# One decoder layer on one core: GpSimd's weight remainder one block later, token tiles prepared two steps ahead

## The chip, the core and the metric

The kernel runs on one core of a Trainium2 chip. The metric is the device time of one launch in microseconds (us), the median of several runs. Names of engines in the rows: PE is TensorE's matmul, PEld its weight load, DVE is VectorE, ACT is ScalarE, POOL is GpSimd, SP is SyncE; a trailing q (SPq, POOLq) is an engine's queue, which issues DMAs and waits.

## The reference, cut to what matters

The layer takes x of shape (4, 1024, 512): a normalisation, attention with 16 query and 8 key heads in which each head keeps the 409 keys that a router picked, an output projection and a residual sum, then a normalisation and a feed-forward part with a shared expert for every token and 64 routed experts of at most 128 tokens each.

```python
def _layernorm(x, axis=-1, eps=1e-05):
    m = jnp.mean(x, axis=axis, keepdims=True)
    v = jnp.var(x, axis=axis, keepdims=True)
    return (x - m) / jnp.sqrt(v + eps)

x = x + attention(_layernorm(x), Wq, bq, Wk, bk, Wv, bv, Wo, bo, Wr, br)
# feed-forward on xf = _layernorm(x), as 4096 tokens of 512
logits = xf @ gate_w.T                       # 64 experts, 6 chosen for a token
h = silu(einsum('ecd,eid->eci', xe, w1)) * einsum('ecd,eid->eci', xe, w3)
ye = einsum('eci,edi->ecd', h, w2)           # routed experts
z = (silu(xf @ sw1.T) * (xf @ sw3.T)) @ sw2.T  # shared expert
x = x + routed_sum + z
```

All of it is float32. The kernel gets that precision from TensorE's faster float32r format by splitting an operand into a high part (the rounded copy, made by ACT) and a low part (the remainder, raw minus high, made by DVE or GpSimd). A product is then three matmuls: high by high, high by low, low by high.

## The kernel before

Five stages follow one another, each a block in which every engine has a program of its own and semaphores order them. The change touches the first stage and the last.

**First stage**, `normalise_and_route` (L127): the 4096 tokens in 8 blocks n of 512, each as 4 slices of 128 tokens. DVE takes means and variances (`take_stats`, L221 and L224), ACT takes the root (L262), DVE's `invert` takes the reciprocal (L228) and right after it the offset, minus mean times reciprocal, a scalar_tensor_tensor of 128x4 (L230). ACT normalises three slices with that offset (L268), GpSimd the fourth with the reciprocal and the mean alone (`normalise_last`, L200). PE turns the block (`turn`, L320), ACT copies out the high part (L299), DVE takes the low part from PSUM and the high part (L237), and PE forms the router's logits. DVE's order in its loop is: low part of block n, `invert(n + 2)`, `take_stats(n + 3)`. Before, GpSimd's loop for block n ran `normalise_last(n)` and then, for n from 3 to 6, `take_low(n - 3)` (L69), the low part of one quarter of the projection weights (128x1024), whose high part ACT made in its own iteration n - 1 (L64). ACT waits ahead of block 7's copies until all four quarters are done, since block 7's transposed parts take the place of the raw weights. The SP queue loads blocks 4 to 7 (L182), one after the turn of a block and behind the store of an earlier block's logits.

**Last stage**, `feed_forward` (L1487): 128 steps i, each one unit of work on PE. A unit is either a routed expert r or one half (a or b) of the shared expert for a token tile of 128; a tile has two such units. The first 20 steps are ten tiles, a and b in turn; from step 20 the 64 experts come in order, with the 22 other tiles' halves set between them. An excerpt of the order, by step: 35 expert 9, 36 expert 10, 37 tile 13a, 38 expert 11, 39 tile 13b, 40 expert 12, 41 expert 13, 42 tile 14a, 43 expert 14, 44 tile 14b, 45 expert 15, 46 tile 15a, 47 expert 16. `tile_begun(j)` gives the tile whose half a is step j.

PE does in iteration i `rise(i)` (the first product, L1877, 24 matmuls), `turn_h(i - 1)`, `fall(i - 2)` (the second product, L1912 to L1914) and, for experts, `turn_x` of the expert two steps on. ACT makes the high parts of tokens (`high_xs`, L1793), of gathered tokens (`high_xr`), of weights (`high_w13`, L1801; `high_w2`, L1809), and the silu (`gate`). DVE makes the low parts of the weights (L1672, L1677), and `scale(r)` (L1715), the expert's output, from step i - 3. GpSimd takes in step i, in this order: `low_xs` of a tile (L1624), the gather of the expert of step i + 4 (L1632) and the scatter of the result of step i - 3 (L1639), an indirect DMA that adds into the output. A scatter is issued only when the one before it has landed. SP's queue in step i: it waits for `xs_low` of a tile and loads the tile after the next into the same buffer (`load_x`, L1585), then waits for DVE's low parts and loads the first weights of a later expert (`load13`, L1577), and then its second weights (`load2`, two pieces, L1580 and L1581). A wait on a queue holds all that stands behind it.

Before, `high_xs`, `low_xs` and the queue's `load_x` of the tile begun at step b stood in iteration b - 1 of ACT, GpSimd and SP.

Of the kernel before, what the change touches and what calls it, by code (L numbers as in the profile page):

```python
# [15 lines left out]
KD = D // P  # L16
# [110 lines left out]
def normalise_and_route(nc, t, qkv, ahead, xt, cs, wide, region, over_sixth, over_seventh):  # L127
# [3 lines left out]
    with ExitStack() as ctx:  # L131
# [62 lines left out]
        @block.gpsimd  # L194
        def _(pool):
            def normalise_last(n):
                pool.wait_ge(inverted, n + 1)
                for j in range(BY_SCALAR, 4):
                    rows = x[n % SLOTS][:, j]
                    nc.gpsimd.tensor_scalar(rows, rows, mv[:, n % SLOTS, j, 0:1], rs[:, n % SLOTS, j:j + 1], ALU.subtract, ALU.mult).then_inc(last_normed, 1)  # L200

            nc.gpsimd.memset(wr[:], 0.0).then_inc(wr_zeroed, 1)
            for n in range(BLOCKS):
                normalise_last(n)
                if 3 <= n < 3 + KD:
                    qkv.take_low(pool, nc.gpsimd, n - 3)

        @block.vector
        def _(dve):
# [1277 lines left out]
def feed_forward(nc, t):  # L1487
# [7 lines left out]
    with ExitStack() as ctx:  # L1495
# [56 lines left out]
        def routed(i):  # L1552

            return sequence[i][1] if 0 <= i < STEPS and sequence[i][0] == ROUTED else None
# [5 lines left out]
        def tile_begun(i):  # L1560

            return shared(i)[0] if shared(i) is not None and shared(i)[1] == 0 else None

        def tile_ended(i):

            return shared(i)[0] if shared(i) is not None and shared(i)[1] == 1 else None
# [7 lines left out]
        @block.sync  # L1574
        def _(sp):
            def load13(r, src):
                sp.dma_start(raw13[:, r % 2], src).then_inc(raw13_in[r % 2], 16)  # L1577

            def load2(r, src):
                sp.dma_start(raw2[:, r % 2, 0:2], src[0:2 * P].rearrange("(c p) d -> p c d", p=P)).then_inc(raw2_in[r % 2], 16)  # L1580
                sp.dma_start(raw2[chunk_rows(2), r % 2, 2], src[2 * P:INTER]).then_inc(raw2_in[r % 2], 16)  # L1581

            def load_x(tile):
                half, j = divmod(tile, 4)
                sp.dma_start(xraw[:, tile % 2], t["xt2"].rearrange("b u p k s -> (b u) p k s")[half, :, :, j * P:(j + 1) * P]).then_inc(x_in[tile % 2], 16)  # L1585

            load_x(0)
            load13(0, t["sw13"][0])
            load_x(1)
            load13(1, t["sw13"][1])  # L1590
            sp.dma_start(ident[:], t["ident"]).then_inc(consts, 16)
            load2(0, t["sw2"][0])
            load2(1, t["sw2"][1])
            for half in range(2):
                sp.dma_start(order[half * EXPERTS:(half + 1) * EXPERTS],
                             t["order"][:, 2 * half:2 * half + 2].rearrange("e b u s -> e (b u s)")).then_inc(order_in, 16)
            sp.dma_start(slot[:], t["slot"]).then_inc(consts, 16)
            sp.dma_start(token_row[:], t["token_row"]).then_inc(consts, 16)
            for r in range(2):
                sp.wait_ge(sup_low, KD * (r + 1))  # L1600
                load13(r, t["w13"][r])
                sp.wait_ge(sdown_low, 3 * (r + 1))
                load2(r, t["w2"][r])
            for i in range(STEPS):
                tile, after, before = tile_begun(i + 1), routed(i + 1), routed(i - 2)
                if i == 0:
                    sp.wait_ge(xs_low, 1)
                    load_x(2)
                if tile is not None and tile + 2 < TILES:
                    sp.wait_ge(xs_low, tile + 1)  # L1610
                    load_x(tile + 2)
                if after is not None and after + 2 < EXPERTS:
                    sp.wait_ge(w13_low, KD * (after + 1))
                    load13(after + 2, t["w13"][after + 2])
                if before is not None and before + 2 < EXPERTS:
                    sp.wait_ge(w2_low, 3 * (before + 1))
                    load2(before + 2, t["w2"][before + 2])
            sp.wait_ge(scattered, 16 * len(links))

        @block.gpsimd  # L1620
        def _(pool):
            def low_xs(tile):
                pool.wait_ge(xs_high, tile + 1)
                nc.gpsimd.tensor_tensor(xs[1][:, tile % 2], xraw[:, tile % 2], xs[0][:, tile % 2].bitcast(F32), ALU.subtract).then_inc(xs_low, 1)  # L1624

            def gather(r):
                if r == 0:
                    pool.wait_ge(rows_found, 6)
                if r >= 3:
                    pool.wait_ge(x_turned, r - 2)  # L1630
                    pool.wait_ge(weighed, r - 2)
                nc.gpsimd.indirect_dma_start(xe[:, r % 3], None, t["xrow"], bass.IndirectOffsetOnAxis(row_at[:, r:r + 1], 0)).then_inc(gathered[r % 3], 16)  # L1632

            def scatter(what, ready, rows, source):
                n = link_of[what]
                pool.wait_ge(ready, what[1] + 1)
                if n:
                    pool.wait_ge(scattered, 16 * n)
                nc.gpsimd.indirect_dma_start(t["out"], bass.IndirectOffsetOnAxis(rows[:, what[1]:what[1] + 1], 0), source, None, compute_op=ALU.add).then_inc(scattered, 16)  # L1639

            def step(i):
                tile, ahead, expert, ended = tile_begun(i + 1), routed(i + 4), routed(i - 3), tile_ended(i - 3)
                if tile is not None:
                    low_xs(tile)
                if ahead is not None:
                    gather(ahead)
                if expert is not None:
                    scatter((ROUTED, expert), y_done, row_at, y[:, expert % 2])
                if ended is not None:
                    scatter((TILE_PART, ended), z_done, token_at, z[:, ended % 2])  # L1650

            low_xs(0)
            pool.wait_ge(padded, 3)
            for i in range(STEPS + 3):
                step(i)
            pool.wait_ge(scattered, 16 * len(links))
# [120 lines left out]
        def _(act):  # L1777
# [11 lines left out]
            def high_xs(tile):  # L1789
                act.wait_ge(x_in[tile % 2], 16 * (tile // 2 + 1))  # L1790
                if tile >= 2:
                    act.wait_ge(up_done, step_of[TILE_PART, 2 * (tile - 2) + 1] + 1)
                nc.scalar.copy(xs[0][:, tile % 2], xraw[:, tile % 2]).then_inc(xs_high, 1)  # L1793
# [41 lines left out]
            def step(i):  # L1835
                if tile_ended(i - 3) is not None:
                    copy_z(tile_ended(i - 3))
                if tile_begun(i + 1) is not None:
                    high_xs(tile_begun(i + 1))
                if routed(i + 1) is not None:  # L1840
                    high_xr(routed(i + 1))
                if routed(i - 2) is not None:
# [247 lines left out]
```

## Time and profile before

| | us |
|---|---|
| median of 3 runs | 1920.46 |
| lowest and highest run | 1916.32 and 1927.72 |
| profiled execution, its own time | 1924.22 |
| its span, first to last instruction | 1922.4 |
| PE busy (share of the span) | 1794.2 (93%) |
| DVE busy | 1333.6 (69%) |
| ACT busy | 1027.1 (53%) |
| POOL busy | 867.3 (45%) |
| mean granted TensorE clock | 0.971 |

The rows come from the profiled execution alone, whose time is 3.76 us over the median of the runs. Shares of busy time are averages over the stages; what ends a wait is read in each stage by itself. In a row of the timeline, the text in brackets is how long the engine stood idle ahead of the instruction and what ended that.

### The profile page before, as it was taken

To read this page: it belongs to the slowest core of one execution; us is meant where nothing else is said; L and a number is where in the kernel's file an instruction comes from. 1 tells how busy PE (TensorE), PEld (TensorE's weight loads), DVE (VectorE), ACT (ScalarE), POOL (GpSimd) and SP (SyncE) were. 2 spreads that over 40 slices of the span, in tenths; PEclk is the share of its full clock that TensorE was granted. 3 is DMA by queue.
4 is the path that set the end of the run, shared out by engine and by line. 5 is a ranking of instruction groups with operands and counts; after the bars stand their busy time and mean duration, and the time that the engine had idled before them with its cause. 6 is when DMAs were issued, how large, how long until landed. Compare 5 with 4: busy or idle time off the path is not lost. (4 is left out here: it accounts for less than half of the span.)

```text
span 1922.4 us, 28024 instructions
## 1 busy us (share of the span) xinstructions
PE 1794.2 (93%) x10057; PEld 1384.3 (72%) x10057; DVE 1333.6 (69%) x2349; ACT 1027.1 (53%) x1909; POOL 867.3 (45%) x790
## 2 busy tenths in 40 slices
PE   5899988999999999998994899999999999999997
PEld 4688865555555555546662899999899999989996
DVE  7699856566566556644985886777777777767774
ACT  5555544555555555553664323665566656555653
POOL 3378777666666666433230123333333434334332
PEclk9899997999999999999997899999999999999998
DMA  6155674343343343226875623889798978988884
GB/s 219 32 177 172 204 220 101 91 96 74 89 102 81 81 99 89 60 68 207 298 259 211 178 44 104 260 240 277 241 271 259 282 241 264 271 253 249 267 255 81
DMA packets 169866, 339.68 MB, mean 177 GB/s; under 512 B 22432, under 2 KB 75424, under 8 KB 160096
## 3 DMA queue, kind: packets, MB, share of 16 engines
q1 hardware_dynamic: 143424, 280.09, 46.0%
q0 software_dynamic: 25600, 57.70, 13.9%
q8 instruction: 81, 1.33, 0.3%
q14 instruction: 57, 0.47, 0.1%
q10 hardware_dynamic: 704, 0.10, 0.0%
HBM read 240.32 MB, written 95.19 MB: 175 GB/s over the span
## 5 line engine op out<-in xcount | busy, mean ns | idle before, releaser
L884 DVE TENSOR_REDUCE c_mx<-c_unit 128x2 f32<-128x832 f32 x256 | 253.0, 1020 | 211.4 <-PE c_unit L1046 210.9
L968 ACT ACTIVATE c_e<-c_ps 128x512 f32<-128x512 f32 x416 | 244.7, 602 | 244.4 <-PE c_ps L1060 217.3
L1672 DVE TENSOR_TENSOR f_w_low<-f_raw,f_w_high 128x704 fp32r<-128x704 f32 x256 | 220.7, 909 | 58.1 <-ACT f_w_high L1801 58.1
L853 POOL TENSOR_TENSOR c_es<-c_e 128x512 f32<-128x512 f32 x128 | 166.9, 1328 | 167.9 <-ACT c_e L968 167.9
L1639 POOL DMA_INDIRECT out<-f_y,f_row_at x64 | 120.3, 1880 | 255.1 <-DMA out<-f_y,f_row_at 124.4
L115 POOL DMA_INDIRECT ahead_rows<-kv_scratch,ahead_rowidx x208 | 198.2, 953 | 58.6 <-issue 55.5
L1801 ACT CAST f_w_high<-f_raw 128x704 fp32r<-128x704 f32 x256 | 185.3, 782 | 55.9 <-PE f_up L1877 55.6
L1821 ACT ACTIVATE f_silu<-f_up 128x352 f32<-128x352 f32 x128 | 59.2, 463 | 204.7 <-PE f_up L1877 204.7
L1877 PE MATMUL f_up<-f_sup_high,f_xs_high 128*128 128x352 f32 x512 | 130.4, 337 | 21.4 <-DVE f_sup_low L1662 16.2
L1677 DVE TENSOR_TENSOR f_w_low<-f_raw,f_w_high 128x512 fp32r<-128x512 f32 (+1 forms) x192 | 132.1, 708 | 22.2 <-ACT f_w_high L1809 22.2
L1639 POOL DMA_INDIRECT out<-f_z,f_token_at x32 | 51.3, 1605 | 189.6 <-DMA out<-f_y,f_row_at 131.3
L1877 PE MATMUL f_up<-f_sup_low,f_xs_high 128*128 128x352 f32 x512 | 126.2, 328 | 0.0
L1877 PE MATMUL f_up<-f_sup_high,f_xs_low 128*128 128x352 f32 x512 | 126.0, 328 | 0.0
L1809 ACT CAST f_w_high<-f_raw 128x512 fp32r<-128x512 f32 (+1 forms) x192 | 114.2, 626 | 21.6 <-PE f_py L1914 20.4
L1877 PE MATMUL f_up<-f_w_high,f_xr_high 128*128 128x352 f32 x512 | 125.6, 326 | 0.0
L1877 PE MATMUL f_up<-f_w_high,f_xr_low 128*128 128x352 f32 x512 | 123.8, 323 | 0.0
L1877 PE MATMUL f_up<-f_w_low,f_xr_high 128*128 128x352 f32 x512 | 123.8, 323 | 0.0
L1728 DVE TENSOR_TENSOR f_h<-f_silu,f_up 128x352 f32<-128x352 f32 x128 | 66.3, 518 | 69.5 <-ACT f_silu L1821 68.2
L1624 POOL TENSOR_TENSOR f_xs_low<-f_xraw,f_xs_high 128x512 fp32r<-128x512 f32 x32 | 46.5, 1454 | 138.0 <-ACT f_xs_high L1793 117.7
L1877 PEld LDWEIGHTS f_up<-f_sup_high,f_xs_high 128*128 128x128 f32 x512 | 89.9, 193 | 24.2 <-issue 22.6
L426 POOL TENSOR_TENSOR b_rot<-b_qkc,b_qks 128x256 f32<-128x256 f32 (+1 forms) x120 | 71.4, 617 | 57.9 <-DVE b_qks L520 55.6
L1079 PE MATMUL c_pout<-c_e,c_v 128*32 128x512 f32 x768 | 97.0, 608 | 0.0
(247 smaller groups left out, 4595.9 us busy)
## 6 DMA issues: line engine op xcount, KB each, us to landing
f_raw<-w SPq DMA_DIRECT2D x64, 1408.0 KB, 6.8
f_raw<-w SPq DMA_DIRECT2D x64, 512.0 KB, 7.4
kv_scratch<-b_kvrow SPq DMA_DIRECT2D x32, 512.0 KB, 3.1
f_raw<-w SPq DMA_DIRECT2D x64, 192.0 KB, 8.8
qh_scratch<-b_qh SPq DMA_DIRECT2D x32, 256.0 KB, 2.7
ql_scratch<-b_ql SPq DMA_DIRECT2D x32, 256.0 KB, 2.3
ahead_q<-qh_scratch SPq DMA_DIRECT2D x32, 256.0 KB, 4.2
c_q<-qh_scratch SPq DMA_DIRECT2D x32, 256.0 KB, 4.4
```

What stands on the lines that cost most here:

```text
L115: nc.gpsimd.indirect_dma_start(self.rows[:, g % 2, n], None, t["kv"][0:(g * 4 // HEADS + 1) * S * KV_HEADS], bass.IndirectOffsetOnAxis(sel ...
L426: engine.tensor_tensor(heads(rot[:, u, cols])[:, :, a:a + DH // 2], heads(qkc[:, u, cols])[:, :, a:a + DH // 2], heads(qks[:, u, cols])[:, ...
L853: nc.gpsimd.tensor_tensor(es[:, u, j], e[:, u, j], e[:, u, 4 + j], ALU.add).then_inc(added, 1)
L884: nc.vector.tensor_reduce(mx[:, h, 2 * m:2 * m + 2, j], unit_of("scores", g, h, p)[:, :, 0:SLOTS], AX_X, ALU.max).then_inc(s1_read, 1)
L968: nc.scalar.activation(e[:, tt % 2, n], ps[at % 2][:], ACT.Exp, scale=SCALE).then_inc(exp_done, 1)
L1079: nc.tensor.matmul(pout[head_rows(j), :], v[:, s, j * FULL + c], e[:, tt % 2, 4 * c + j], start=(c == 0), stop=False)
L1639: nc.gpsimd.indirect_dma_start(t["out"], bass.IndirectOffsetOnAxis(rows[:, what[1]:what[1] + 1], 0), source, None, compute_op=ALU.add).the ...
L1672: nc.vector.tensor_tensor(w13[1][:, at], raw13[:, r % 2, k], w13[0][:, at].bitcast(F32), ALU.subtract).then_inc(w13_low, 1)
L1677: nc.vector.tensor_tensor(w2[1][rows, at], raw2[rows, r % 2, c], w2[0][rows, at].bitcast(F32), ALU.subtract).then_inc(w2_low, 1)
L1801: nc.scalar.copy(w13[0][:, chunk % RING13], raw13[:, r % 2, k]).then_inc(w13_high, 1)
L1809: nc.scalar.copy(w2[0][rows, chunk % RING2], raw2[rows, r % 2, c]).then_inc(w2_high, 1)
L1877: done = nc.tensor.matmul(up[i % 2][:, part, 0:INTER], x, w[:, cols], start=first, stop=last)
```

## The change

In the first stage GpSimd takes the low part of a quarter of the weights one block later: behind `normalise_last(4)` to `normalise_last(7)` in place of 3 to 6. In the last stage ACT's `high_xs`, GpSimd's `low_xs` and the SP queue's `load_x` for the tile begun at step b are issued in iteration b - 2 in place of b - 1. Nothing is computed in another way, and no buffer is added.

```diff
@@ normalise_and_route, gpsimd @@
             for n in range(BLOCKS):
                 normalise_last(n)
-                if 3 <= n < 3 + KD:
-                    qkv.take_low(pool, nc.gpsimd, n - 3)
+                if 4 <= n < 4 + KD:
+                    qkv.take_low(pool, nc.gpsimd, n - 4)
@@ feed_forward, sync @@
             for i in range(STEPS):
-                tile, after, before = tile_begun(i + 1), routed(i + 1), routed(i - 2)
+                tile, after, before = tile_begun(i + 2), routed(i + 1), routed(i - 2)
@@ feed_forward, gpsimd @@
             def step(i):
-                tile, ahead, expert, ended = tile_begun(i + 1), routed(i + 4), routed(i - 3), tile_ended(i - 3)
+                tile, ahead, expert, ended = tile_begun(i + 2), routed(i + 4), routed(i - 3), tile_ended(i - 3)
@@ feed_forward, scalar @@
             def step(i):
                 if tile_ended(i - 3) is not None:
                     copy_z(tile_ended(i - 3))
-                if tile_begun(i + 1) is not None:
-                    high_xs(tile_begun(i + 1))
+                if tile_begun(i + 2) is not None:
+                    high_xs(tile_begun(i + 2))
```

## Rows read from the trace of the kernel before

**Rows 1.** Waits of PE from 1160 us on: who for whom, total, times, longest

```profile
PE f_up L1877 <- POOL f_xs_low L1624: 5.1, 2, 2.7
```

**Rows 2.** Busy time in two stretches: length, PE, PEld, DVE, ACT, POOL, PEclk, DMA

```profile
1400.00:1700.00 300.00, 300.00 (x1757) 278.81 (x1757) 225.81 (x365) 181.26 (x330) 112.30 (x72) 1.00 0.88 263
1700.00:1750.00 50.00, 47.58 (x270) 44.16 (x270) 33.96 (x55) 26.42 (x49) 18.53 (x13) 0.97 0.84 248
```

**Rows 3.** Timeline, first stage, blocks 3 and 4: start, length, instruction

```profile
28.42 0.16 DVE L230 SCALAR_TENSOR_TENSOR a_offset<-a_mv,a_rs 128x4 f32<-128x4 f32 x1
28.48 2.08 POOL L200 TENSOR_SCALAR a_x<-a_x,a_mv,a_rs 128x512 f32<-128x512 f32 x1 [4.19 <-DVE a_rs L228]
30.90 1.09 PE L320 MATMUL a_turned<-ahead_ident,a_x 128*128 128x128 f32 x8 [0.32 <-ACT a_x L268]
...
34.58 2.40 POOL L69 TENSOR_TENSOR qkv_low<-a_qkv_raw,qkv_high 128x1024 fp32r<-128x1024 f32 x1 [4.02 <-ACT qkv_high L64]
34.73 2.28 DVE L230 SCALAR_TENSOR_TENSOR a_offset<-a_mv,a_rs 128x4 f32<-128x4 f32 x1
36.97 2.07 POOL L200 TENSOR_SCALAR a_x<-a_x,a_mv,a_rs 128x512 f32<-128x512 f32 x1
```

**Rows 4.** Timeline, first stage, around its last block

```profile
59.67 2.40 POOL L69 TENSOR_TENSOR qkv_low<-a_qkv_raw,qkv_high 128x1024 fp32r<-128x1024 f32 x1 [3.92 <-ACT qkv_high L64]
64.40 3.16 PE L320 MATMUL a_turned<-ahead_ident,a_x 128*128 128x128 f32 x16 [2.45 <-ACT a_x L268]
66.73 1.99 ACT L299 CAST xt_high<-a_turned 128x512 fp32r<-128x512 f32 x4
```

**Rows 5.** DVE's PSUM subtractions: group in stage one; then timeline beside GpSimd

```profile
L237 DVE TENSOR_TENSOR xt_low<-a_turned,xt_high 128x512 fp32r<-128x512 f32 x32 | 19.9, 684 | 9.1 <-ACT xt_high L299 9.1
...
1718.67 1.88 POOL L1624 TENSOR_TENSOR f_xs_low<-f_xraw,f_xs_high 128x512 fp32r<-128x512 f32 x1
1718.93 0.69 DVE L1722 TENSOR_TENSOR f_xr_low<-f_px,f_xr_high 128x512 fp32r<-128x512 f32 x1 [0.24 <-ACT f_xr_high L1815]
```

**Rows 6.** Last load of a token block: its issue, and its DMA to landing

```profile
43.81 0.42 SPq L182 DMA_DIRECT2D a_x<-x  x1
...
a_x<-x SPq DMA_DIRECT2D x1, 1024.0 KB, 5.9
```

**Rows 7.** Timeline of PE: begin of the rises of steps 37, 42 and 47

```profile
1302.29 0.57 PE L1877 MATMUL f_up<-f_sup_high,f_xs_high 128*128 128x352 f32 x2
...
1335.08 0.57 PE L1877 MATMUL f_up<-f_sup_high,f_xs_high 128*128 128x352 f32 x2
...
1370.79 0.57 PE L1877 MATMUL f_up<-f_w_high,f_xr_high 128*128 128x352 f32 x2
```

**Rows 8.** Timeline of GpSimd: scatters of experts 12 and 13, low part of tile 15

```profile
1353.39 1.58 POOL L1639 DMA_INDIRECT out<-f_y,f_row_at  x1 [2.72 <-DMA out<-f_z,f_token_at]
...
1361.04 1.58 POOL L1639 DMA_INDIRECT out<-f_y,f_row_at  x1 [4.28 <-DMA out<-f_y,f_row_at]
1362.06 1.86 POOL L1624 TENSOR_TENSOR f_xs_low<-f_xraw,f_xs_high 128x512 fp32r<-128x512 f32 x1
```

**Rows 9.** Expert 10's second weights: issue, load_x, landing, cast, output before, its product

```profile
1296.81 0.47 SPq L1581 DMA_DIRECT2D f_raw<-w  x1
1297.93 0.52 SPq L1585 DMA_DIRECT2D f_xraw<-xt_scratch  x1
...
f_raw<-w SPq DMA_DIRECT2D x1, 192.0 KB, 10.0
...
1307.17 0.63 ACT L1809 CAST f_w_high<-f_raw 128x512 fp32r<-128x512 f32 x1
...
1310.15 0.74 DVE L1715 TENSOR_SCALAR f_y<-f_py,f_weight 128x512 f32<-128x512 f32 x1
...
1312.78 0.48 PE L1912 MATMUL f_py<-f_w_high,f_ht_high 128*128 128x512 f32 x1
```

**Rows 10.** Timeline of ACT: high part of tile 2, in iteration 3

```profile
1084.76 0.62 ACT L1793 CAST f_xs_high<-f_xraw 128x512 fp32r<-128x512 f32 x1 [3.40 <-DMA f_xraw<-xt_scratch]
```

## The prediction, made before the changed kernel ran

> **What bounds the kernel now.** I read the waits of PE first, because PE is busy 93% of the span, then the busy time by stretches, then the timeline of the two stages that the change touches. In the last stage PE is the bound: from 1400 to 1700 us it is busy 300.00 of 300.00 us at the full granted clock [rows 2]. From 1160 us on it waits just twice, 5.1 us together, both times for GpSimd's low part of a token tile [rows 1]. So nothing that makes the preparation there cheaper can pay; only those two stalls, and what the clock loses behind them, are to be had. In the first stage no engine is full. There a chain goes round: reciprocal and offset on DVE, normalising on ACT, turning on PE, high part on ACT, low part on DVE, next reciprocal. What lengthens one link lengthens every block.
>
> **First stage, what goes.** In block 3 the offset, a 128x4 instruction, takes 0.16 us. In block 4 it takes 2.28 us, and it lies beside GpSimd's low part of the weights, which began 0.15 us before it and took 2.40 us [rows 3]. The fourth slice of the same block waits behind that low part on GpSimd as well: 36.97 in place of some 34.8 us. This happens once in each of four blocks; PE's turns 3 and 7 begin at 30.90 and 64.40 us, 8.38 us a block [rows 3, 4]. With the order swapped, GpSimd meets a new reciprocal with nothing of its own ahead of it, so the offset gives back 2.28 - 0.16 = 2.12 us, four times: **-8.5 us**. A block is then 6.26 us.
>
> Where does the low part lie then? It begins when the fourth slice is done, 2.07 us after the reciprocal, and ends 2.40 us later, some 4.5 us into the block of 6.26 us, ahead of the next reciprocal by 1.8 us. Beside it DVE runs the statistics, which read one operand, and the subtraction from PSUM, 0.68 us alone. A subtraction of the same form in the last stage took 0.69 us with GpSimd's subtraction beside it from end to end [rows 5]. I take no cost. At worst: the four subtractions end the block, so they begin 6.26 - 4 x 0.68 = 3.5 us into it, and held until 4.5 they would cost 1 us a block, 4 in all. The row of block 4 agrees with a rule of the Trainium skill, SBUF — State Buffer, section "Who interferes with whom": DVE's second port is also GpSimd's, an instruction of DVE with two SBUF operands contends with one of GpSimd that reads SBUF, and who issues first shuts the other out for the whole instruction. By that rule the fourth slice, too, could shut out the offset. The rows say that it doesn't come to that: the offset was first by 0.06 us and kept its 0.16 us [rows 3]. It is a rival below.
>
> Two waits could become late. ACT's wait ahead of block 7: its copies began at 66.73 us [rows 4], 58.2 after the shift. The last quarter now follows the last fourth slice: the reciprocal ahead of 59.67 us [rows 4] moves three blocks' gain earlier, to 53.3; plus 2.07 and 2.40 is 57.8. It is there 0.4 us early: no cost, 0.5 us at worst. The load of block 7 took 5.9 us from 43.81 us [rows 6]; it stands behind logits that only one gain has moved, so it goes out at 41.7 and lands at 47.6. DVE wants it after the offset of block 6, at 34.73 + 2 x 6.26 + 0.16 = 47.4 [rows 3]: **+0.2 us**.
>
> **Last stage, what goes.** Five steps from 37 to 42 take 1335.08 - 1302.29 = 32.79 us; from 42 to 47, with the same number of experts and tile halves, 35.71 [rows 7]. The first stall thus costs 2.9 us. The second lies after 1700 us: PE is idle 2.4 us, and the granted clock is 0.97 over 50 us [rows 2], which is 3 us at 1.2 in place of 2.4 GHz, so some 1.5 us of work lost: 3.9. Together **-6.8 us**. Does the change remove them? The low part of tile 15 stood behind the scatter of expert 13, which waited for the scatter before it until 1361.04, and it began at 1362.06 [rows 8]. One iteration earlier it stands behind the scatter of expert 12, issued at 1353.39; there it would end before 1358 us, and PE wants it at 1361. That is early by the length of one scatter, and the second stall has the same shape. I take both as gone.
>
> **Last stage, what is added.** ACT: the high part, 0.62 us, moves one iteration back; ACT is busy 181 of 300 us there [rows 2], so it hides in idle time. At the start tile 2 is late: ACT waited 3.40 us for its load, to 1084.76 us [rows 10]. That wait now stands one iteration earlier, ahead of the silu of step 2, and DVE, which ranks tokens there, gets its product later. PE had nearly a step of cover: **+0.4 us**, between 0 and 1.
>
> SP's queue is the edit that I trust least. In iteration b - 2 the wait for the low part now stands ahead of `load13` and `load2`; before, it stood in b - 1, where no load13 was due. Behind the waiting queue are the weights of two experts. For tile 13 (b = 37) GpSimd runs iterations 35 and 36 with no scatter between them, so its low part ends when it did, and the queue gets past it at 1297.93. The second piece for expert 10 went out at 1296.81; now it follows load_x (0.52 us), load13 and its first piece, at about 1299.3: 2.5 us late. Cover: it lands after 10.0 us, at 1306.8, and ACT takes it at 1307.17, 0.4 us. Behind that, the output of expert 9, which stands behind expert 10's remainders on DVE, ends at 1310.89, and PE wants it at 1312.78, 1.9 us [rows 9]. So 2.5 late meets 2.3 of cover: 0.2 us for such a tile. Some eight of the 22 tiles have this shape; the others have looser loads or an earlier low part. Between nothing (the load that no longer competes lands sooner) and 1 us for each of eight: **+2 us**, near the lower end, because one slip of PE moves all later steps away from the scatters.
>
> **Sum.** -8.5 + 0.2 - 6.8 + 0.4 + 2 = -12.7 against the profiled 1924.22: 1911.5. That execution lies 3.8 us over the median of the three, 1920.46. A stall that depends on when a scatter lands needn't come in every execution; the lowest run, 1916.32, is about the profiled one less both stalls. From there -8.5 + 0.2 + 0.4 + 2 gives 1910.4. I take **1911**, since the changed kernel should not have the stalls to vary by: 0.5% under the median before.
>
> **Rivals.** *The covers hold*: neither the start nor the weights cost anything: 1924.2 - 15.1 = 1909. For it: PE hides most. Against: the 0.2 us above is already on the wrong side. *The stalls come again*: GpSimd lags by its scatters, and a PE that no longer stalls keeps that lag, so a later tile or weight stalls it: only the first stage gains, 1924.2 - 8.3 = 1916, up to 1919. For it: 2.4 to 2.9 us each came from lag. Against: one scatter more of slack for the two tiles. *The first stage doesn't do what it should*: the fourth slice takes the port ahead of the offset, 2.07 us in each of four blocks, and only the last stage gains: 1924.2 - 4.4 = 1920. Against it is block 3 [rows 3]. *Slower*: SP waits for the low part ahead of the weights, and GpSimd's lag makes the wait longer than the cover of 2.3 us. It decides at a low part about 2.3 us later against load13's turn than today's 2 to 3; one that is 5 us late costs 2.5 us at each of 20 tiles: 1924.2 - 15.1 + 50 = 1959. Against: a PE that waits lets the scatters catch up.
>
> **Chances.** Forecast 0.55 (1907 to 1915), covers hold 0.20 (1909), stalls again 0.12 (1916 to 1919), first stage fails 0.06 (1920), slower 0.07 (1959). The range, 1904 to 1922, leaves out the slow rival and some tails, and takes in the bounds of the start and the weights. About 0.5% of the time, 9.6 us, is what a measurement can tell from no change; it lies at 1910.9, inside the forecast. Half of the forecast and the second case are faster: 0.48; the other half, the third and the fourth are the same: 0.45; slower 0.07.
>
> **What would show it.** The offset at 0.16 us in all blocks and the turns 6.3 us apart, or not. ACT's copies of block 7 without a wait for GpSimd. No wait of PE for a token tile's low part. In ACT's waits of the last stage, DMA waits of the second-weight casts grow from near nothing to a few us at some tiles: the cost that I put at 2 us, if PE shows it. I am wrong if blocks stay at 8 us, or if PE waits for weights at most tiles.

## The result, and the profile after

The median went from 1919.82 us (4 runs, 1916.32 to 1927.72) to 1901.5 us (1898.3 to 1931.38); the ratio is 0.9897, with an interval of 0.9864 to 0.9931. That is 18.3 us. The forecast was 1911, and the lower end of the range was 1904. The profiled execution of the changed kernel is its longest, 1931.38 us, a slow one that the ratio leaves out. It is 30 us over the median, and the stages that the change touches are nevertheless shorter in it. Why that is so is half of what follows.

The first stage, timeline of the kernel after (start, length, instruction, idle time ahead of it and what ended that); these lines answer to [rows 3] and [rows 4]:

```profile
35.26 0.17 DVE L230 SCALAR_TENSOR_TENSOR a_offset<-a_mv,a_rs 128x4 f32<-128x4 f32 x1
35.32 2.08 POOL L200 TENSOR_SCALAR a_x<-a_x,a_mv,a_rs 128x512 f32<-128x512 f32 x1 [4.23 <-DVE a_rs L228]
37.36 2.36 POOL L69 TENSOR_TENSOR qkv_low<-a_qkv_raw,qkv_high 128x1024 fp32r<-128x1024 f32 x1
38.95 2.48 DVE L237 TENSOR_TENSOR xt_low<-a_turned,xt_high 128x512 fp32r<-128x512 f32 x4 [0.84 <-ACT xt_high L299]
...
48.34 1.88 DVE L221 BATCH_NORM_STATS2 a_stats<-a_x 128x6 f32<-128x512 f32 x3 [0.33 <-DMA a_x<-x]
...
57.03 2.44 PE L320 MATMUL a_turned<-ahead_ident,a_x 128*128 128x128 f32 x16 [0.35 <-ACT a_x L268]
56.65 2.37 POOL L69 TENSOR_TENSOR qkv_low<-a_qkv_raw,qkv_high 128x1024 fp32r<-128x1024 f32 x1
59.35 1.99 ACT L299 CAST xt_high<-a_turned 128x512 fp32r<-128x512 f32 x4
```

The offset of block 4 takes 0.17 us in place of 2.28. GpSimd's slice is first now and its low part lies behind it. That low part ends at 39.72 us, so it lies beside the first 0.77 us of DVE's four subtractions from PSUM. As a group they take 2.48 us, which is what such a group takes in the kernel before in a block without a low part (at 16.43 us). The last turn begins at 57.03, not at 64.40.

The last stage: busy time in the two stretches of [rows 2] (length, PE, PEld, DVE, ACT, POOL, granted clock, DMA), and GpSimd's low part of tile 15 with the rise that reads it, of [rows 8]:

```profile
1400.00:1700.00 300.00, 300.00 (x1757) 278.59 (x1756) 236.39 (x365) 180.50 (x326) 112.63 (x76) 1.00 0.87 266
1700.00:1750.00 50.00, 50.00 (x294) 46.29 (x293) 36.49 (x60) 29.86 (x56) 18.93 (x13) 1.00 0.84 255
```

```profile
1363.47 1.89 POOL L1624 TENSOR_TENSOR f_xs_low<-f_xraw,f_xs_high 128x512 fp32r<-128x512 f32 x1
...
1375.05 0.57 PE L1877 MATMUL f_up<-f_sup_high,f_xs_high 128*128 128x352 f32 x2
```

The low part ends at 1365.36, 9.7 us ahead of PE; before, PE waited for it. From 1130 us on PE waits for no token tile any more.

The start of that stage, timeline of the kernel after, ACT and then PE; the second line answers to [rows 10]:

```profile
1083.94 0.48 ACT L1827 CAST f_ht_high<-f_ph 128x384 fp32r<-128x384 f32 x1 [1.82 <-PE f_ph L1906]
1096.84 0.62 ACT L1793 CAST f_xs_high<-f_xraw 128x512 fp32r<-128x512 f32 x1 [12.42 <-DMA f_xraw<-xt_scratch]
1097.36 0.46 ACT L1821 ACTIVATE f_silu<-f_up 128x352 f32<-128x352 f32 x1
1098.99 0.52 PE L1906 MATMUL f_ph<-f_ident,f_h 128*128 128x128 f32 x3 [3.59 <-DVE f_ht_low L1732]
```

ACT stands 12.42 us at the load of tile 2, with the silu of step 2 behind it, and PE runs out of work for 3.59 us.

**The two kernels by stages.** The table is worked out from the first and last instructions of each stage: the end of the router's logits (L274), the begin of attention (L1046) and its length (to the end of L968), what lies between it and the first rise of the last stage, and from that rise (L1877) to the end of the span. The runs of the experiments are set beside the two kernels, since they carry the argument. "Lost" counts the copies of attention over 2 us, explained below.

| kernel | logits end | attention begins | attention | between | last stage | span | lost |
|---|---|---|---|---|---|---|---|
| before | 74.43 | 289.11 | 577.61 | 193.05 | 862.66 | 1922.4 | 4 |
| after | 65.64 | 279.28 | 595.34 | 196.74 | 858.23 | 1929.6 | 13 |
| e4 (before, again) | 72.99 | 286.57 | 574.67 | 192.48 | 858.04 | 1911.8 | 3 |
| e3 (after, again) | 65.14 | 278.49 | 571.88 | 191.15 | 857.24 | 1898.8 | 1 |
| e1 (first stage alone) | 65.07 | 279.89 | 585.52 | 193.05 | 855.85 | 1914.3 | 7 |
| e2 (last stage alone) | 73.40 | 288.30 | 586.90 | 192.16 | 854.60 | 1922.0 | 9 |
| e10 (before, PSUM) | 73.39 | 287.06 | 571.82 | 191.85 | 861.79 | 1912.5 | 0 |
| e9 (after, PSUM) | 64.47 | 279.65 | 571.54 | 192.16 | 859.03 | 1902.4 | 0 |
| e11 (after, PSUM, late) | 64.49 | 277.93 | 571.50 | 191.17 | 857.29 | 1897.9 | 0 |
| e12 (after, late) | 65.50 | 277.50 | 573.14 | 192.59 | 851.87 | 1895.1 | 1 |

Between before and after the begin of attention gives -9.83 us and the last stage -4.43. But attention, which the change doesn't touch, is 17.7 us longer in the profile of after. It runs from 571.5 to 595.3 us over these ten profiles, more than anything that the change does.

### The profile page after: what moved, and what is told of

Read it like the earlier page. It is cut to its first block and busy times, and to the rows that moved or that the text cites. A ratio compares the mean times of both kernels' runs of the same rounds, so it can differ in the third digit from the quotient of the medians.

```text
span 1929.6 us, 28024 instructions
## 1 busy us (share of the span) xinstructions
PE 1794.5 (93%) x10057; PEld 1379.2 (71%) x10057; DVE 1352.8 (70%) x2349; ACT 1027.3 (53%) x1909; POOL 859.9 (45%) x790
## 5 line engine op out<-in xcount | busy, mean ns | idle before, releaser
L968 ACT ACTIVATE c_e<-c_ps 128x512 f32<-128x512 f32 x416 | 244.7, 602 | 262.1 <-PE c_ps L1060 235.0
L1677 DVE TENSOR_TENSOR f_w_low<-f_raw,f_w_high 128x512 fp32r<-128x512 f32 (+1 forms) x192 | 148.3, 795 | 23.4 <-ACT f_w_high L1809 23.2
L1877 PE MATMUL f_up<-f_sup_high,f_xs_high 128*128 128x352 f32 x512 | 128.9, 333 | 16.1 <-DVE f_sup_low L1662 15.7
L1877 PE MATMUL f_up<-f_w_high,f_xr_high 128*128 128x352 f32 x512 | 125.5, 326 | 0.0
L1877 PE MATMUL f_up<-f_sup_low,f_xs_high 128*128 128x352 f32 x512 | 125.0, 326 | 0.0
L1877 PE MATMUL f_up<-f_sup_high,f_xs_low 128*128 128x352 f32 x512 | 124.6, 325 | 0.0
L1877 PE MATMUL f_up<-f_w_high,f_xr_low 128*128 128x352 f32 x512 | 123.8, 323 | 0.0
L1877 PE MATMUL f_up<-f_w_low,f_xr_high 128*128 128x352 f32 x512 | 123.8, 323 | 0.0
L1624 POOL TENSOR_TENSOR f_xs_low<-f_xraw,f_xs_high 128x512 fp32r<-128x512 f32 x32 | 52.8, 1650 | 153.8 <-ACT f_xs_high L1793 135.6
L1079 PE MATMUL c_pout<-c_e,c_v 128*32 128x512 f32 x768 | 102.3, 638 | 0.0
L1877 PEld LDWEIGHTS f_up<-f_sup_high,f_xs_high 128*128 128x128 f32 x512 | 88.6, 191 | 18.4 <-issue 16.7
```

What stands on the lines that cost most here:

```text
L968: nc.scalar.activation(e[:, tt % 2, n], ps[at % 2][:], ACT.Exp, scale=SCALE).then_inc(exp_done, 1)
L1079: nc.tensor.matmul(pout[head_rows(j), :], v[:, s, j * FULL + c], e[:, tt % 2, 4 * c + j], start=(c == 0), stop=False)
L1677: nc.vector.tensor_tensor(w2[1][rows, at], raw2[rows, r % 2, c], w2[0][rows, at].bitcast(F32), ALU.subtract).then_inc(w2_low, 1)
L1877: done = nc.tensor.matmul(up[i % 2][:, part, 0:INTER], x, w[:, cols], start=first, stop=last)
```

## Experiments

**One half at a time.** Does the sum of the two stages make the 18.3 us, or does one of them give more than it was charged with? e1 holds only the first hunk of the diff, e2 only the others; e3 and e4 are the changed and the unchanged kernel once more, on the same chip.

```diff
 e1_front, on the kernel before
-                if 3 <= n < 3 + KD:
-                    qkv.take_low(pool, nc.gpsimd, n - 3)
+                if 4 <= n < 4 + KD:
+                    qkv.take_low(pool, nc.gpsimd, n - 4)
 e2_ffn, on the kernel before: in sync, gpsimd and scalar of feed_forward (lines shortened)
-                tile = tile_begun(i + 1)
+                tile = tile_begun(i + 2)
```

> Only GpSimd's low part of the weights is moved one block later; the last stage is that of the kernel before. Theory 1 (the two parts add up, and the untouched stages between them take the same time): the turns come 6.3 us apart, the time falls by 8.1 us, from 1919.8 to 1911.7. Theory 2 (the stages in between run otherwise when they begin 8 us earlier): the time falls by 12 us or more, 1908 or less, with the attention stage shorter than the 577.6 us that it took in the profile of before.

> Only the token tiles are prepared two steps ahead; the first stage is that of the kernel before. Theory 1 (the parts add up): the rest of the 18 us, so a fall by 10 us, to 1910; PE waits for no low part of a token tile, and the stage gains what two stalls cost, 6.8 us, less a wait of some 4 us for tile 2 at its start, unless the kernel before has more stalls in its usual executions than in its profile. Theory 2 (the gain beyond the sum sits in the stages between): only 3 to 5 us, 1915 to 1917.

> The changed kernel once more, for a profile of an execution at its usual time near 1901. Theory 1: the attention stage takes 577.6 us as in the profile of before, and the last stage, from its first product to the end, is 10 us shorter than the 858.2 us of the first profile of after. Theory 2: the last stage takes 858 us again, and the attention stage 567 us or less.

> The kernel before once more, for a second profile. If its stalls for token tiles come and go with the scatters, PE waits for the low part of another set of tiles than the two of the first profile, with 0 to 8 us in all. If they are fixed by the order of steps, the same two stand there again, tiles 15 and 26, with 5.1 us. Time 1916 to 1928 in either case.

Measured against before on that chip (1916.58, 26 runs): e1 1911.31, ratio 0.9964 (0.9945 to 0.9983); e2 1916.99, 0.9997 (0.9971 to 1.0023); e3 1906.29, 0.9951 (0.9936 to 0.9967); e4 1920.63, 1.0017 (1.0 to 1.0035). So the changed kernel is 10.3 us under before here, not 18.3, and the unchanged one run again stands 4 us off itself. The first stage alone gives 5.3 us by the medians, though attention begins 9.2 us earlier in its profile; the last stage alone gives nothing by the medians, though it is 8.1 us shorter in its profile. In both profiles attention had taken the gain back: 585.5 and 586.9 us. Both are profiles of the longest of their ten runs; the others have no trace. Nor is one profile of before a firm base for the last stage: e2's is 8.1 us shorter than before's and 3.4 shorter than e4's.

Of the expectations, e1 and e2 stand at the times that the first theory and the second had named (1911.7, and 1915 to 1917). But before ran at 1916.58 here and not at 1919.8, so the falls are 5.3 us and none, where 8.1 and 3 to 5 were named. The shorter attention of the second theory is in neither profile. In e3 the last stage is as long as in the first profile, as theory 2 said, and attention takes 571.9 us, neither 577.6 nor 567. In e4 the stall of tile 26 stands again, with 3.2 us, and the one of tile 15 does not. In the first stage of e2 the offset is held as it was before, GpSimd's low part 0.14 us ahead of it:

```profile
34.94 2.40 POOL L69 TENSOR_TENSOR qkv_low<-a_qkv_raw,qkv_high 128x1024 fp32r<-128x1024 f32 x1 [4.02 <-ACT qkv_high L64]
35.08 2.27 DVE L230 SCALAR_TENSOR_TENSOR a_offset<-a_mv,a_rs 128x4 f32<-128x4 f32 x1
```

**What swings in attention.** DVE's groups in the kernel after and in e3, which are the same program: one line in each stands out, the copy that widens the inverses from 128x16 to 128x512 for a matmul of PE.

```profile
L904 DVE COPY c_wide<-c_inv 128x512 f32<-128x512 f32 x32 | 41.5, 1296 | 1.1
```

```profile
L904 DVE COPY c_wide<-c_inv 128x512 f32<-128x512 f32 x32 | 26.5, 827 | 1.1
```

The spread of its 32 instances in after (min, median and max in ns) and one of them, with GpSimd's additions beside it and the matmul that waits for it:

```profile
L904 DVE COPY c_wide<-c_inv x32: 427/997/2680, 324.4 to 880.0; 128x512 f32<-128x512 f32 x32
...
467.14 2.57 POOL L853 TENSOR_TENSOR c_es<-c_e 128x512 f32<-128x512 f32 x2
467.74 2.25 DVE L904 COPY c_wide<-c_inv 128x512 f32<-128x512 f32 x1
470.05 0.44 PE L1113 MATMUL c_psm<-ahead_ident,c_wide 128*128 128x128 f32 x2 [1.15 <-DVE c_wide L904]
```

The same place in e3:

```profile
463.51 2.76 POOL L853 TENSOR_TENSOR c_es<-c_e 128x512 f32<-128x512 f32 x2
464.11 0.99 DVE L904 COPY c_wide<-c_inv 128x512 f32<-128x512 f32 x1
465.16 0.55 PE L1113 MATMUL c_psm<-ahead_ident,c_wide 128*128 128x128 f32 x3
```

In both, the copy begins 0.60 us after the first of two additions. In e3 it gets its turn between the two: 0.99 us, and the additions take 2.76. In after, both additions go first: they take 2.57, and the copy is done only at 469.99, 0.28 us behind them. Every second copy, up to the last four, takes about 0.5 us in both. So the same instructions in the same order end in one of two ways, 1.26 us apart, and nothing that this view shows decides which. A row of windows shows the price (the first two of after, the last of e3):

```profile
467.70:486.90 19.20, 17.40 (x113) 9.60 (x112) 10.45 (x15) 11.00 (x23) 13.59 (x13) 1.00 0.30 66
725.90:746.70 20.80, 18.99 (x113) 10.06 (x112) 10.44 (x14) 10.99 (x23) 13.58 (x13) 0.92 0.28 61
```

```profile
464.10:482.00 17.90, 17.24 (x112) 9.61 (x112) 9.27 (x14) 11.00 (x23) 13.75 (x13) 1.00 0.30 71
```

The same work takes 17.9 us with the short copy and 19.2 with the long one. PE is idle for 0.66 us in the one and for 1.80 in the other. In some cases it takes 20.8: PE's idle time is 1.81 us again, but the granted clock of that stretch is 0.92, with 3.4 us at 1.2 in place of 2.4 GHz. With 1.3 us for each lost copy and half of the time at the lower clock (13.7 us in after, 10.2 in e1 and e2, none in before, e3 and e4, counted from 340 to 840 us), a base fitted at 570.3 gives 575.5, 594.0, 584.5, 587.1, 571.6 and 574.2 for before, after, e1, e2, e3 and e4; the table has 577.6, 595.3, 585.5, 586.9, 571.9 and 574.7.

**Taking the contention away.** That fit is an argument, not a proof. Theory 3 says that this copy makes the swing, theory 4 that it follows from something else. The first attempt had DVE write the wide tile straight from PSUM by one reciprocal, without the copy; e5, e6 and e7 put that on the kernel after, before and e1, and e8 on after with another edit, told below.

```diff
 e5_wide_both, e6_wide_before, e7_wide_front, e8_wide_late: attention, vector (lines shortened, waits left out)
-                nc.vector.reciprocal(inv[:], psm[:, 0:HALF:DH])
-                nc.vector.tensor_copy(wide[:], inv[:], each element 32 times over)
+                nc.vector.reciprocal(wide[:], psm[:, 0:HALF:DH], each element 32 times over)
 e8_wide_late and, by itself, e12_late: feed_forward; tile_due(i) in place of tile_begun(i + 2)
+        def tile_due(i):
+            near = tile_begun(i + 1)
+            return near if near is not None and near < BEFORE // 2 else tile_begun(i + 2) if i + 2 >= BEFORE else None
```

> The changed kernel, and in the attention stage DVE writes the widened reciprocals of the sums in one instruction straight from PSUM, in place of a reciprocal of 128x16 and a copy of 128x512 from SBUF to SBUF. Theory 3 (the spread of the executions, and with it the unexplained 6 to 10 us of the first result, is a race in the attention stage: DVE's copy is shut out by GpSimd's addition whenever that comes first): the stage takes 572 us or less every time, no wide write is longer than about 1 us, and the times lie within 6 us of one another, at 1902 or less. Theory 4 (the spread comes from the clock or from memory): the stage varies between 572 and 595 us as before, and so does the time.

> The kernel before with the same one-instruction widening. Theory 3: its times, too, close up to within 8 us, and lie 12 to 13 us over those of the changed kernel with that edit (8.1 us of the first stage and 4.5 us of the last). Theory 4: as spread out as the kernel before, 1904 to 1924.

> Only the first stage's part of the change, with the one-instruction widening. If the first stage gives 8.1 us by itself: 8 us under the kernel before with that edit. What lies between this and the changed kernel with that edit is the last stage's part: 4.5 us by my sum, 0 if moving the tiles gives nothing.

> The changed kernel with the one-instruction widening, but the first ten token tiles, those of the first 20 steps, are prepared one step ahead as before; only the other 22 are two steps ahead. If the wait for tile 2's load costs at the start of the last stage as the profile of after shows: 2 to 4 us under the changed kernel with that edit, and no wait of PE for the high or low part of the turned h of step 1. If that wait costs nothing: the same.

Measured: 2023.85, 2039.24, 2025.23 and 2020.68 us, against 1923.63 for before on that chip; ratios 1.051 (1.0475 to 1.0544), 1.0595 (1.0564 to 1.0627), 1.0537 (1.0502 to 1.0571) and 1.0512 (1.048 to 1.0543). As a cure it misfired, since a reciprocal costs by its elements, even by those that it reads over again; DVE's group in e5:

```profile
L902 DVE RECIPROCAL c_wide<-c_psm 128x512 f32<-128x512 f32 x32 | 107.2, 3349 | 24.0 <-PE c_psm L1105 24.0
```

But as a test it speaks: with no SBUF source, all four profiles have 107.2 us for the 32 instances, and attention takes 686.7, 686.1, 687.8 and 685.8 us, 2.1 us apart where it was 23. The whole times don't close up as far: the four runs of each lie 10.0, 5.4, 13.2 and 5.5 us apart, where 6 and 8 had been expected for e5 and e6. On this base the change is worth 2039.24 - 2023.85 = 15.4 us, the first stage alone 14.0, where 12 to 13 and 8 were expected.

The second attempt leaves the reciprocal small but writes it back into PSUM, so that the copy reads PSUM and not SBUF. e9 is this on the kernel after, e10 on before, e11 on after with the late start of e8, and e12 is after with the late start alone.

```diff
 e9_psum_both, e10_psum_before, e11_psum_late: attention, vector (lines shortened)
-                nc.vector.reciprocal(inv[:], psm[:, 0:HALF:DH])
+                nc.vector.reciprocal(psm[:, 0:HALF:DH], psm[:, 0:HALF:DH])
-                nc.vector.tensor_copy(wide[:], inv[:], each element 32 times over)
+                nc.vector.tensor_copy(wide[:], psm[:, 0:HALF:DH], each element 32 times over)
```

> The kernel after the change, but in the attention stage the inverses go back into PSUM (128x16, 248 ns before) and DVE widens them from there to SBUF: nothing left out. Theory 3 (the attention stage's length swings because GpSimd's additions of two SBUF tiles shut out DVE's widening copy when they come first, and the executions' spread and the part of the first result beyond the forecast's sum come from that): the copy out of PSUM takes one time in all 32 instances, by the nearest rows of the trace (a copy of 128x256 out of PSUM 407 ns, a product of 128x512 with PSUM 673 ns) some 0.65 to 0.7 us; the attention stage is 572 us or less, with no stretch at half clock in it; the highest time stands under 5 us above the lowest; median 1897 to 1903. Theory 4 (the spread has another source, the copy only follows it): the copy is even but the stage still swings, and the times spread over 8 us or more as in e1_front and e2_ffn.

> The same edit of the attention stage on the kernel before the change. Theory 3: attention stage within 3 us of that of e9_psum_both; the difference of the two kernels' medians is then that of the stages the change touches, 9 us in the first stage and 2 to 5 in the last: this one at 1909 to 1914, 11 to 15 above e9_psum_both, spread under 5 us. Theory 4: spread of 8 us or more, and the difference anywhere from 5 to 20.

> e9_psum_both with one more edit: the first ten token tiles are loaded, rounded and split one step ahead, as before the change, and the others two. Theory 5 (the two steps ahead cost at the start of the last stage, where loads have just begun: the wait of 12.4 us for the load of tile 2 and the fourth rise coming 4.6 us late in the profile after the change, and two steps ahead are wanted only where expert parts lie between tiles): last stage shorter by 2 to 5 us than in e9_psum_both, no wait of ACT over 4 us for a token tile, median 2 to 5 us lower. Rival (the late rise is only made up later from slack and costs nothing at the end): same within 1.5 us.

> The kernel after the change with that last edit alone, the attention stage as it was. Theory 5: 2 to 5 us below e3_both on the same base, so 1901 to 1904 by its median there, with the spread of the attention stage in it (7 us or more from lowest to highest). Rival: no difference from the kernel after the change, 1906.

Measured against before on that chip (1916.83, 19 runs): e9 1903.38 (1900.01 to 1904.98), ratio 0.9923 (0.9893 to 0.9952); e10 1913.1 (1908.79 to 1918.07), 0.9973 (0.9954 to 0.9992); e11 1899.51 (1895.56 to 1903.4), 0.9902 (0.9872 to 0.9933); e12 1902.49 (1896.89 to 1907.96), 0.9931 (0.9903 to 0.9959). The copy in e9:

```profile
L904 DVE COPY c_wide<-c_psm x32: 691/691/693, 324.6 to 856.6; 128x512 f32<-128x512 f32 x32
```

It takes 691 to 693 ns in all 32 places, and attention is 571.54, 571.82 and 571.50 us in e9, e10 and e11. No copy is lost, and from 340 to 840 us the clock doesn't fall. For the length of attention theory 3 stands: the contention of that one copy makes it swing. By the medians it is worth 3.7 us to the kernel before (e10). The expectation was right for e9's copy, stage and spread (4.97 us), and its median lies 0.4 over what was named. For e10 the stage and the median were right. The spread was not: its 12 runs lie 9.3 us apart, which is what theory 4 had named, where the 19 of before on that chip lie 23.1 apart. So part of the spread lies elsewhere; and e10 lies 9.7 us above e9, not 11 to 15.

**A second line that swings.** "Between" is 196.74 us in after and at most 193.05 in the other nine profiles of the table. In after GpSimd's additions begin 0.40 us ahead of four DVE instructions of 128x64 with two tensors of SBUF (L1336), and these take 4.74 us; PE then waits 2.52 us. In e3, the second fence, the same four are done before the additions begin, in 0.87 us:

```profile
1010.85 5.06 POOL L1375 TENSOR_TENSOR d_x<-d_x,d_wide 128x512 f32<-128x512 f32 x4 [10.02 <-DMA d_x<-x]
1011.25 4.74 DVE L1336 SCALAR_TENSOR_TENSOR d_gates<-d_ex,d_itot,d_mask 128x64 f32<-128x64 f32 x4
1016.65 0.50 PE L1434 MATMUL d_po<-wo_high,d_ah 128*128 128x512 f32 x1 [2.52 <-DVE first_x L1290]
```

```profile
984.74 0.87 DVE L1336 SCALAR_TENSOR_TENSOR d_gates<-d_ex,d_itot,d_mask 128x64 f32<-128x64 f32 x4
985.69 5.04 POOL L1375 TENSOR_TENSOR d_x<-d_x,d_wide 128x512 f32<-128x512 f32 x4 [11.37 <-DMA d_x<-x]
```

All 32 instances of the line together take 12.8 us in after and 13.0 to 13.1 in e5, e6 and e8, and 8.9 to 9.0 in the other ten profiles. No run edits this line, so what it costs is read here and not tested.

**The start of the last stage.** e11 and e12 load, round and split the first ten tiles one step ahead, as before the change, and only the others two steps ahead. e11 is 3.9 us under e9, e8 3.2 under e5, and e12 3.8 under e3, which ran on another chip. ACT's wait for tile 2 shrinks from 12.42 us in after and 10.96 in e9 to 5.46 in e11 and 5.50 in e12:

```profile
1066.58 0.62 ACT L1798 CAST f_xs_high<-f_xraw 128x512 fp32r<-128x512 f32 x1 [5.50 <-DMA f_xraw<-xt_scratch]
```

That is not the 4 us that I had named, and e11's last stage is only 1.7 us shorter than e9's, not 2 to 5; e12's is 5.4 shorter than e3's. The effect on the medians is the one expected, and e11 is the fastest of the twelve. But of the 4.5 us between the profiles of e9 and e11 2.7 lie in stages that the late start doesn't touch, so the medians alone don't give its worth. PE's waits say more: ahead of the rise of step 4 PE waits 3.59, 1.18, 2.21, 2.09 and 2.13 us for DVE's low part of a turned h in after, e2, e3, e9 and e5, and never over 0.5 us in the other nine profiles.

**What else moves in the last stage.** The part from the rise of step 4 to the end goes with the stalls of PE in it, whatever else is edited:

| kernels | PE waits from there, us (times), for | rise of step 4 after the first | from there to the end |
|---|---|---|---|
| before, e10, e6 | 5.1 (2), 5.8 (2), 5.2 (2), token tiles | 29.27, 26.35, 27.50 | 833.4, 835.4, 835.2 |
| e4, e1, e7 | 3.2 (1), 2.2 (1), 2.7 (1), token tiles | 25.69, 26.74, 25.83 | 832.4, 829.1, 829.5 |
| after, e2 | none | 30.97, 27.72 | 827.3, 826.9 |
| e12, e8 | none | 25.56, 26.50 | 826.3, 826.5 |
| e3 | 0.6 (2), second weights | 28.49 | 828.7 |
| e9, e5 | 3.4 (2), 3.6 (2), an expert's output | 28.00, 29.91 | 831.0, 831.3 |
| e11 | 3.1 (2), an expert's output; 0.4 (1), second weights | 26.58 | 830.7 |

The stalls for token tiles are in all six profiles of kernels that prepare them one step ahead, and in none of the other eight. Tile 26's is in all six; tile 15's is in before, e10 and e6 alone. In their place, three of the eight have two stalls for an expert's output. The longer one in e9, in the order of time: GpSimd, the SP queue (issues), ACT, DVE, PE, and the DMA of the second piece (KB, us to landing):

```profile
1634.58 1.89 POOL L1624 TENSOR_TENSOR f_xs_low<-f_xraw,f_xs_high 128x512 fp32r<-128x512 f32 x1
1636.50 0.52 SPq L1585 DMA_DIRECT2D f_xraw<-xt_scratch  x1
1637.07 0.62 SPq L1577 DMA_DIRECT2D f_raw<-w  x1
...
1638.21 0.47 SPq L1581 DMA_DIRECT2D f_raw<-w  x1
1651.05 1.14 ACT L1809 CAST f_w_high<-f_raw 128x512 fp32r<-128x512 f32 x2 [5.19 <-DMA f_raw<-w]
1652.91 0.75 DVE L1715 TENSOR_SCALAR f_y<-f_py,f_weight 128x512 f32<-128x512 f32 x1
1653.76 0.47 PE L1912 MATMUL f_py<-f_w_high,f_ht_high 128*128 128x512 f32 x1 [2.16 <-DVE f_y L1715]
...
f_raw<-w SPq DMA_DIRECT2D x1, 192.0 KB, 12.8
```

The low part ends at 1636.47, and 0.03 us later the queue, which stood waiting for it, sends the tile's load and behind it the weights. The second piece lands after 12.8 us, ACT has waited 5.19 us for it, DVE's output of the expert before stands behind its remainders, and PE waits 2.16 us. All nine stalls for weights or an expert's output come in the step after a tile's first half. The first of e5, 2.25 us at step 38, is at the product of expert 10 that the prediction worked out.

## Why the prediction was wrong, and where it was right

**The first stage was right.** Forecast -8.5 + 0.2. The offset takes 0.17, a block 6.3 us (the last 6.7), the low part delays no link of the chain, the load of block 7 is 0.33 us late (forecast 0.2), and ACT's copies of block 7 don't wait for GpSimd. The logits end 8.8 us earlier; over the nine profiles with the first hunk and the five without it (the table, with e5 to e8) the means are 65.1 and 73.7, that is -8.6. The rival in which the fourth slice shuts out the offset didn't come.

**The stalls were right as a mechanism, and the size is near.** Forecast -6.8. With no stall the part from step 4 on takes 826.7 us on the mean of four profiles; the six one step ahead take 832.5: -5.8, and for before alone, which the forecast was made on, -6.7. That such a stall "needn't come in every execution" was right for tile 15's and not for tile 26's.

**The weights on SP's queue: the mechanism was right, and so is its mean, but it comes in lumps.** Forecast +2, from a cover of 2.3 us over a slip of 2.5 at each of eight tiles. In four profiles out of eight it costs nothing, in e3 some 2, in three 4.0 to 4.6 us, by two stalls of 1.3 to 2.3 us each, through the chain that [rows 9] named: load, cast, output of the expert before, product. What I had not sized is the landing, 12.8 us in place of 10.0; in the profile of before such a piece took up to 14.6.

Of the rivals, "the stalls come again" came true in this shape, for weights in place of tokens. "Slower" was this same mechanism, with 2.5 us at each of 20 tiles; it never passed three stalls.

**The start was mis-sized.** Forecast +0.4, at most 1. The rise of step 4 comes 29.0 us after the first on the mean of the five profiles that prepare all tiles two steps ahead, 26.9 one step ahead, and 26.2 with the late start: +2.1 to +2.8, though single profiles overlap (27.72 to 30.97 against 25.69 to 29.27). What failed in this term is "PE had nearly a step of cover": PE waits 1.2 to 3.6 us there. The load of tile 2 comes no earlier: it lets ACT go 25.0 us after the first rise before and 25.5 after. But ACT asks for it one step sooner, and the silu of step 2 stands behind the wait. I had named that silu and given it a cover that I had not read from any row.

The four terms now make -8.6 - 5.8 + 1.8 + 2.1 = -10.5, where the forecast had -12.7. Four pairs of profiles (after and before, e3 and e4, e9 and e10, e5 and e6) give -14.3, -8.9, -10.2 and -10.6 for the touched stages, begin of attention and last stage together. As for the difference, then, the sum wasn't far off, but only its first half is firm. The last stage was to give 4.4 us and gives 1.9 by these terms: 858.1 us on the mean of the five profiles two steps ahead throughout, and 859.4 one step ahead. By the medians its part is nothing (e2 against before), 5.0 us (e3 under e1) and 1.4 (e5 under e7). That the forecast is 0.9951 of the median before, which is what e3 measured, is in part luck: the 12.7 us were taken from an execution 3.8 us over that median.

**The base and the range failed.** I subtracted the sum from one execution, 1924.22, and checked it against the lowest of three, 1916.32, which I took for "the profiled one less both stalls". That is false: every profile one step ahead has a stall, also e4's at 1913.55, with 3.2 us. What sets a profiled execution high or low is above all attention, at 571.5 to 595.3 us, a stage that the sum put at nothing. The step that failed is "the changed kernel should not have the stalls to vary by": it made the stalls the only thing that varies, so the range held the uncertainty of my terms and nothing for the executions, though three runs lay there 11.4 us apart. The unchanged kernel has run 66 times now, on several chips: 1904.64 to 1931.24, median 1918.05, with six of them above the one that I started from. A difference of 10 to 13 us from that median gives 1905 to 1908, and executions that lie up to 13 us under their median would have put the low end of the range under 1900. The same changed kernel run again (e3) has 1906.29, inside the range as it was stated.

The rule that I cited for the offset acts here too. In after the copy of 128x512 out of SBUF takes 2.25 us beside GpSimd's additions, and the one out of PSUM 0.69 in every place. The Trainium skill, SBUF — State Buffer, section "Who interferes with whom", counts a copy among the instructions that can take the port pair shared with GpSimd, and says that issue order decides. The first part agrees with these rows. The second holds for the first addition but not for the next: in after the copy began at 467.74, inside the first addition, which ended at 468.4 or so, and yet the second went ahead of it; in e3 the copy did. I had applied the rule to the line that the change moves, and not to the other lines of its kind; L1336 is one more.

**What stays open.** The first result's 18.3 us are 3 to 9 more than the later pairs gave by medians (9.7 for e9 and e10, 10.3 for e3 and before, 14.3 for e3 and e4, 15.4 for e5 and e6). From the median before, 1919.82, the four terms as measured give 1909.3; the other 7.8 us are in no trace. That attention was short in the other runs is likely, by the 24 us between its ends, but those runs have no profile. Nor is it known what decides which way a copy goes, or what makes the rest of the spread in e10, whose profile has no hold at L1336.

## What to carry to other kernels

Before a sum is subtracted from a profile, look at what the untouched stages do from run to run, and put that spread into the range; a kernel's lowest run isn't its profile less the stalls you know. When a port is contended in one place, list every copy and every instruction with two SBUF operands on DVE beside GpSimd, since one of them may swing by itself, and a source in PSUM is a cheap way out: 691 ns every time in place of 427 to 2680. When a step is moved ahead, ask first whether its data comes earlier as well; if not, the wait only holds what is queued behind it, and preparing early pays only where there is lag to absorb (the stalls of tiles 15 and 26).

## What the runs showed of the hardware that was not expected

- DVE's reciprocal costs by the elements it writes: 3349 ns for 128x512 and 248 for 128x16, some 6.25 ns for each further element of a row, where the copy of 128x512 from PSUM takes 691.
- A copy that waits for GpSimd's instruction to end doesn't always get the next turn: 0.99 or 2.25 us at the same place in two executions of one program, with 13 copies over 2 us in one and 1 in the other.
- One stall of PE can cost more than itself: of the 20.8 us in the window from 725.90, 1.3 over e3's 17.9 are the longer copy, and the other 1.6 come with 3.4 us at the lower clock.
